# Spectral filters formed from sums and differences of matrices, on four quarters of TensorE

### What is the reference?

```python
U_plus  = irfft(Vf * rfft(u, n=4096))[:sl]            # 16 filters phi, u: (b, sl, 64)
U_minus = irfft(Vf * rfft(u * sgn, n=4096))[:sl] * sgn
out  = einsum('btkd,k,kde->bte', U_plus,  sigma ** 0.25, Mpp)
out += einsum('btkd,k,kde->bte', U_minus, sigma ** 0.25, Mpm)
out += sum(einsum('btd,de->bte', shift(u, i), Mu[i]) for i in range(3))
x = x + binary_conv3x3(group_norm(x))
t = x + attention(layer_norm(x))
t = t + selected_branch(out(layer_norm(t)))
```

### What was edited?

Frequencies f and f + 2048 have spectra whose parts from even r are the same and from odd r are opposite. The spectra are now stored as rows of even r (with the sum of plus and minus matrices, and taps 0 and 2: 54 rows from 0) and rows of odd r (with their difference, and tap 1: 51 rows from 64). From the ninth unit on, `kernel_unit_halves` forms for the lower 16 of 32 frequencies a sum part and a difference part, each with half the rows and half the columns, in two row halves of the array times two column groups. Filters are then low = sums + high, high = sums - high: ACT copies the first unit's parts and POOL mixes them; DVE copies one part of the second unit and mixes both. The negation in the doubling of xd moves from POOL to ACT. The spectra are stored with twelve DMAs instead of one. The first eight units are formed as before.

```diff
-SPLIT = 3 * ROWS
+SUMS, DIFF = 3 * (K + 2), 64
+SPLIT = DIFF + 3 * (K + 1)
...
+            def kernel_unit_halves(half, u, bank):
+                for q in range(8):
+                    for n in range(2):
+                        for part, rows in enumerate((slice(0, SUMS), slice(DIFF, SPLIT))):
+                            for g in range(2):
+                                last = nc.tensor.matmul(psum[g * C:(g + 1) * C, bank + part, q * C:(q + 1) * C].rearrange("p (s k f) -> p s k f", s=2, k=2),
+                                                        x_parts[rows, n, 8 * u + q, :],
+                                                        y_parts[rows, half, n, :, g, :].rearrange("p s (k f) -> p s k f", k=2)[:, :, :, 0:F2 // 2],
+                                                        start=n == 0, stop=n == 1)
+                last.then_inc(kern_done, 1)
...
 # TensorE, before products
-                    pe.wait_ge(xd_doubled, 4 * v)
+                    pe.wait_ge(xd_doubled, 2 * v)
+                    pe.wait_ge(xd_turned, 2 * v)
+                if k % 2 == 0 and h == 0 and v > 0:
+                    pe.wait_ge(gk_mixed, 2 * v)
-                    kernel_unit(half, 4 * (k % 2) + 2 * h + n, 4 + 2 * n)
+                    kernel_unit_halves(half, 4 * (k % 2) + 2 * h + n, 4 + 2 * n)
...
 # DVE, second unit of a half-step
+            def mix_unit(j, k, h):
+                half, u = (k // 2 + 1) % 2, 4 * (k % 2) + 2 * h + 1
+                dve.wait_ge(kern_done, UNITS + 16 * j + 4 * k + 2 * h + 2)
+                done = DVE_EARLY + 3 * (8 * j + 2 * k + h)
+                low, high, sums = gk_part(half, u, 0), gk_part(half, u, 1), unit_view(psum[:, 6, :])
+                nc.vector.tensor_copy(high, unit_view(psum[:, 7, :])).then_inc(kern_ready_dve, 1)
+                dve.wait_ge(kern_ready_dve, done + 1)
+                nc.vector.tensor_tensor(low, sums, high, ALU.add).then_inc(kern_ready_dve, 1)
+                dve.wait_ge(kern_ready_dve, done + 2)
+                nc.vector.tensor_tensor(high, sums, high, ALU.subtract).then_inc(kern_ready_dve, 1)
-                        copy_unit((k // 2 + 1) % 2, 4 * (k % 2) + 2 * h, UNITS + 16 * j + 4 * k + 2 * h, 4, (1,))
+                        mix_unit(j, k, h)
...
 # ACT, first unit, and the negation
+                    due(act, gk_mixed, 8 * j + 2 * k + h)
+                    nc.scalar.copy(unit_view(sums_raw[:, :]), unit_view(psum[:, 4, :])).then_inc(kern_ready, 1)
+                    nc.scalar.copy(gk_part(half, u, 1), unit_view(psum[:, 5, :])).then_inc(kern_ready, 1)
+            def turn_sign(j, k, h):
+                act.wait_ge(xd_ready, 8 * j + 2 * k + h + 1)
+                nc.scalar.activation(xd[0:C, k % 2, :, :, B + 16 * h:B + 16 * h + 16, :].rearrange("p s w b o -> p (s w) (b o)"),
+                                     xd[C:P, k % 2, :, :, 16 * h:16 * h + 16, :].rearrange("p s w b o -> p (s w) (b o)"),
+                                     ACT.Copy, scale=-1.0).then_inc(xd_turned, 1)
...
 # POOL
+            def mix_unit(v, h):
+                half, u = (v // 2 + 1) % 2, 4 * (v % 2) + 2 * h
+                pool.wait_ge(kern_ready, ACT_EARLY + 2 * (2 * v + h) + 2)
+                pool.wait_ge(xd_doubled, 2 * v + h + 1)
+                low, high, sums = gk_part(half, u, 0), gk_part(half, u, 1), unit_view(sums_raw[:, :])
+                nc.gpsimd.tensor_tensor(low, sums, high, ALU.add).then_inc(gk_raw, 1)
+                pool.wait_ge(gk_raw, 2 * v + h + 1)
+                nc.gpsimd.tensor_tensor(high, sums, high, ALU.subtract).then_inc(gk_mixed, 1)
```

More of the change, by code:

```diff
@@ L177, in tables @@
     rows = np.stack([np.stack([parts[Y_PARTS[n][at]] for n in range(2)], 2) for at in range(3)])
-    rows = (rows.view(np.uint32) >> 16).astype(np.uint16).reshape(3 * TAPS, VLO // 2 * 2 * 8 * F2)
-    t["tap_parts"] = np.ascontiguousarray(rows).view(np.float32)
+    placed = np.zeros((DIFF - 3 * K + 3,) + rows.shape[2:], dtype=np.float32)
+    for at in range(3):
+        placed[2 * at], placed[2 * at + 1], placed[DIFF - 3 * K + at] = rows[at, 0], rows[at, 2], rows[at, 1]
+    placed = (placed.view(np.uint32) >> 16).astype(np.uint16).reshape(len(placed), VLO // 2 * 2 * 8 * F2)
+    t["tap_parts"] = np.ascontiguousarray(placed).view(np.float32)
     mixer = np.zeros((P, 2, SPLIT + NM))
@@ L185, in tables @@
     for at in range(3):
-        mixer[p, 0, 2 * K * at + K * (p // C) + p % K] = 1
+        mixer[p, 0, K * at + p % K] = 1
+        mixer[p, 0, DIFF + K * at + p % K] = 1.0 - 2.0 * (p // C)
         for i in range(NM):
-            for tap in range(TAPS):
-                mixer[TAPS * i + tap, 1, 6 * K + TAPS * at + tap] = 1
+            for tap, row in ((0, 3 * K + 2 * at), (2, 3 * K + 2 * at + 1), (1, DIFF + 3 * K + at)):
+                mixer[TAPS * i + tap, 1, row] = 1
     mixer[p, 0, SPLIT + p % C // K] = 1
@@ L193, in tables @@
     third = np.zeros((P, 1))
-    third[4 * K:6 * K] = third[6 * K + 2 * TAPS:SPLIT] = 1
+    third[2 * K:3 * K] = third[3 * K + 4:SUMS] = third[DIFF + 2 * K:DIFF + 3 * K] = third[SPLIT - 1] = 1
     t["third_part"] = third
@@ L199, in tables @@
     t["channel_mean"] = (ch[:, None] == ch[None, :]) / (2 * B)
-    t["r_sign"] = ((-1.0) ** np.arange(P))[:, None]
+    t["r_even_odd"] = np.stack([np.arange(P) % 2 == 0, np.arange(P) % 2 == 1], 1)
     ind = np.array([[[float(R * i + 8 * g < T // f) for g in range(RG)] for f in FRACS] for i in range(P)])
@@ L265, in build @@
                 phi_spec = p0("phi_spec", [P, K, R])
-                phi_r = p0("phi_r", [P, VLO, 2, K])
+                phi_t = p0("phi_t", [P, VLO, K])
+                phi_r = p0("phi_r", [P, VLO, 2, 2, K])
                 dft_a = p0("dft_a", [P, P])
@@ L270, in build @@
                 channel_mean = p0("channel_mean", [P, P])
-                r_sign = p0("r_sign", [P, 1])
+                r_even_odd = p0("r_even_odd", [P, 2])
                 inside_rows = p0("inside_rows", [P, NM, RG])
@@ L302, in build @@
                 mix = p0("mix", [SPLIT, C * C])
-                filters = p0("filters", [6 * K, VLO // 2, 8 * F2])
-                y_all = p0("y_all", [SPLIT, VLO // 2, 2, 8 * F2], BF16)
+                filters = p0("filters", [P, VLO // 2, 8 * F2])
+                y_first = p0("y_first", [7 * K, VLO // 2, 8 * F2], BF16)
+                y_second = p0("y_second", [7 * K, VLO // 2, 8 * F2], BF16)
                 x_second = mats[0:SPLIT, 0:C * C // 2].bitcast(BF16)
@@ L331, in build @@
             dft_rv = p2("dft_rv", [P, 2, P])
+            sums_raw = p2("sums_raw", [P, C * 8])
         gk = (shared[:, :, :].rearrange("p k n -> p (k n)").rearrange("p (s n e) -> p s n e", s=2, e=C), gk_odd[:, :, :, :])
@@ L356, in build @@
         x_cast, x_removed, y_cast, y_removed = sem("x_cast"), sem("x_removed"), sem("y_cast"), sem("y_removed")
+        taps_stored = sem("taps_stored")
         y_stored, y_loaded = sem("y_stored"), [sem(f"y_loaded{k}") for k in range(2)]
@@ L378, in build @@
         r_done, xd_ready, kern_done, kern_ready = sem("r_done"), sem("xd_ready"), sem("kern_done"), sem("kern_ready")
-        xd_doubled = sem("xd_doubled")
-        kern_ready_dve = sem("kern_ready_dve")
+        xd_doubled, xd_turned = sem("xd_doubled"), sem("xd_turned")
+        kern_ready_dve, gk_raw, gk_mixed = sem("kern_ready_dve"), sem("gk_raw"), sem("gk_mixed")
         prod_done, pr_ready, turned, f2_done, zr_ready = (
@@ L435, in spec_rows, with gk_part, unit_view @@
             return slice(at * R, (at + 1) * R)
+        def gk_part(half, u, part):
+            return gk[half][:, :, :, 8 * u:8 * u + 8].rearrange("p s (k f) e -> p (s k) f e", k=2)[:, :, part * (F2 // 2):(part + 1) * (F2 // 2), :]
+        def unit_view(flat):
+            return flat.rearrange("p (e m f) -> p m f e", e=8, m=4)
         def x_bank(v, h, i):
@@ L483, in _ @@
             sp.drain().then_inc(phase0_over, 1)
-            sp.wait_ge(y_cast, 5)
-            sp.wait_ge(load_taps, 32)
-            sp.dma_start(y_dram.rearrange("p q n -> p (q n)"), y_all[:, :, :, :].rearrange("p q m n -> p (q m n)")).then_inc(y_stored, 16)
+            sp.wait_ge(y_cast, 4)
+            for n in range(2):
+                for at in range(3):
+                    part = y_first if Y_PARTS[n][at] == 0 else y_second
+                    for half in range(2):
+                        rows = slice(DIFF * half + K * at, DIFF * half + K * (at + 1))
+                        sp.dma_start(y_dram[rows, :, 8 * F2 * n:8 * F2 * (n + 1)], part[rows, :, :]).then_inc(y_stored, 16)
             def load_y(pair, half):
@@ L492, in load_y @@
                              y_dram[:, bass.ds(pair, 1), :].rearrange("p o n -> p (o n)")).then_inc(y_loaded[half], 16)
-            sp.wait_ge(y_stored, 16)
+            sp.wait_ge(y_stored, 16 * 12)
+            sp.wait_ge(taps_stored, 32)
             for pair in range(2):
@@ L687, in filters_r @@
                     vlo = 4 * n + m
-                    for at in range(3):
```

(76 more changed lines are left out.)

### What did one profiled run look like?

One profiled execution on the slowest core, in us unless ns is written; L12 is line 12 of the kernel. 1 busy time (PEld: TensorE's weight loads), 2 busy tenths in 40 slices (PEclk: granted clock), 3 DMA queues, 4 the chain that ended last, 5 costly groups with the idle time before them and its releaser, 6 DMA issues.

```text
span 1196.8 us, 33241 instructions
## 1 busy us (share of the span) xinstructions
PE 983.0 (82%) x13530; PEld 671.8 (56%) x13530; DVE 730.8 (61%) x1107; ACT 584.1 (49%) x906; POOL 508.4 (42%) x199
## 2 busy tenths in 40 slices
PE   1587788999999999986899999999999836845566
PEld 1464677777777777753666776776776512312222
DVE  4567879988989898864354555555555413533333
ACT  1037247777778777762465666666666500000000
POOL 2026216666666666671465666666665400000000
PEclk9897789999999999999899999999999968887777
DMA  8999715789889888966789777777777789999987
GB/s 232 224 240 212 226 55 157 193 225 234 219 219 238 221 229 213 226 155 165 157 238 235 200 184 200 185 196 187 197 187 190 178 252 367 392 382 360 345 341 297
DMA packets 176959, 273.97 MB, mean 229 GB/s; under 512 B 16708, under 2 KB 154452, under 8 KB 158036
## 3 DMA queue, kind: packets, MB, share of 16 engines
q1 hardware_dynamic: 171872, 244.12, 75.2%
q10 hardware_dynamic: 4978, 28.20, 6.1%
HBM read 152.07 MB, written 120.21 MB: 228 GB/s over the span
## 4 chain that ended last, share of the span: by engine, by line
PE 47%; DMA 34%; issue 5%; ACT 5%; DVE 5%; SPq 3%; POOL 0%; ACTq 0%; DVEq 0%
PE psum L891 11%; DMA res_odd<-t_store 10%; PE psum L747 9%; DMA t_store<-x 8%; DMA shared<-in_x 7%; PE psum L805 6%; PE psum L863 5%; PE psum L912 5%; DMA zv<-inv_r_store 4%; PE psum L776 3%; DMA out_dram<-res_odd 3%; PE psum L789 3%; PE psum L680 2%; ACT near L1347 2%; DMA spec_a_store<-spec_a 1%
## 5 line engine op out<-in xcount | busy, mean ns | idle before, releaser
L1524 POOL TENSOR_SCALAR xd<-xd 64x1024 f32<-64x1024 f32 x62 | 171.5, 2767 | 160.6 <-DVE xd L1208 160.6
L970 PE MATMUL psum<-zv,idft_v_crop 128*98 128x512 f32 x256 | 139.3, 709 | 90.7 <-DMA zv<-inv_r_store 90.7
L1506 POOL TENSOR_TENSOR u<-x,mean 98x2048 f32<-98x2048 f32 x32 | 115.9, 3621 | 107.6 <-DVE mean L1182 107.6
L970 PEld LDWEIGHTS psum<-zv,idft_v_crop 128*98 128x98 f32 x256 | 49.7, 200 | 181.2 <-issue 137.9
L1496 POOL TENSOR_TENSOR u<-u,rstd 98x2048 f32<-98x2048 f32 x32 | 115.9, 3622 | 79.6 <-DVE rstd L1173 79.6
L1208 DVE STREAM_TRANSPOSE xd<-psum 128x512 f32<-128x512 f32 x132 | 86.6, 696 | 96.1 <-PE psum L863 96.1
L805 PE MATMUL psum<-bits,conv_same 128*128 128x196 bf16 x768 | 139.3, 250 | 6.9 <-ACT convc L1376 6.7
L805 PE MATMUL psum<-near,conv_next 128*128 128x196 bf16 x768 | 138.9, 249 | 0.0
L776 PE MATMUL psum<-u,dft_a_crop 98*128 98x512 f32 x256 | 124.6, 611 | 16.2 <-ACT spec_a L1367 15.2
L747 PE MATMUL psum<-y_parts,x_parts 105*64 105x128 bf16 x4096 | 127.6, 220 | 2.4 <-issue 2.4
L747 PEld LDWEIGHTS psum<-y_parts,x_parts 105*64 105x64 bf16 x4096 | 119.5, 110 | 7.8 <-issue 6.9
(11 more groups left out here) (147 smaller groups left out, 1627.6 us busy)
## 6 DMA issues: line engine op xcount, KB each, us to landing
shared<-in_x SPq DMA_DIRECT2D x60, 784.0 KB
zv<-inv_r_store SPq DMA_DIRECT2D x16, 2048.0 KB, 38.5
spec_a_store<-spec_a SPq DMA_DIRECT2D x60, 512.0 KB, 9.2
sa<-spec_a_store SPq DMA_DIRECT2D x30, 1024.0 KB, 5.8
t_store<-x SPq DMA_DIRECT2D x32, 784.0 KB
inv_r_store<-zr_even SPq DMA_DIRECT2D x128, 128.0 KB, 2.9
inv_r_store<-zr_odd SPq DMA_DIRECT2D x128, 128.0 KB, 2.9
res_odd<-t_store SPq DMA_DIRECT2D x16, 784.0 KB
```

Of the source, the lines that this page charges most:

```text
L970: nc.tensor.matmul(psum[0:A, m % 8, :], idft_v_crop[:, n, :], zv[:, g, 8 * n:8 * n + 8, h, :], start=True, stop=True).then_inc(v_inverse, 1)
L1506: nc.gpsimd.tensor_tensor(u[0:A, (k - 2) % 4, :].rearrange("p (r d) -> p r d", d=C), x1[0:A, k % 2, :].rearrange("p (r d) -> p r d", d=C), ...
L1524: nc.gpsimd.tensor_scalar(xd[0:C, k % 2, :, :, B + 16 * h:B + 16 * h + 16, :].rearrange("p s w b o -> p (s w) (b o)"), xd[C:P, k % 2, :, : ...
```

### How long did it take before?

| | |
|---|---|
| median of 3 runs (lowest, highest) | 1220.3 us (1208.91, 1232.03) |
| profiled execution | 1198.59 us, span 1196.8 us |
| PE / PEld busy | 983.0 us (82%) / 671.8 us (56%) |
| DVE / ACT / POOL busy | 730.8 (61%) / 584.1 (49%) / 508.4 us (42%) |
| PE busy from 700 to 760 us | 59.77 of 60 us, granted clock 1.00 |
| PE, unit matmuls (L747) | 4096, 127.6 us busy |
| ACT, copy of 128x512 f32 (L1414) | mean 586 ns |
| POOL, negation of 64x1024 f32 (L1524) | mean 2767 ns |

### What was predicted before the run?

TensorE, over 98% busy, was taken to bound the 32 steps: units 0.75 us less, DVE's delay 0.3 and POOL's up to 0.1 more, so 5.90 falls to about 5.5 us, 60 x 0.4 = 24 us less: 1196 us, range 1165 to 1240.

### Faster or slower?

Slower: a run takes 11.4% more time than it did.

| | before | changed |
|---|---|---|
| median | 1218.14 us | 1347.33 us (1344.37 to 1365.51) |
| ratio | | 1.114, 95% interval 1.105 to 1.123 |
| span of the profiled execution | 1196.8 us | 1342.9 us |
| PE busy, matmuls | 983.0 us, 13530 | 1009.0 us, 17434 |
| first to last forward transform | 557.2 to 940.6 us | 557.4 to 1070.4 us |

The kernel became 11.4% slower. Ratios here compare undisturbed executions: one that took over 1.5% longer than the fastest of its kernel is left out. The 32 frequency steps, measured from the first to the last forward transform, went from 383.4 to 513.0 us: 129.6 us, as much as the medians differ. The profiled executions differ by 16 us more, in the last phase, which the change does not touch.

A forecast was written before the change was run, and what follows sets the result against it.

The forecast's parts named there:

- issue should allow it: TensorE's units in the 32 steps: instructions issue fast enough for 128 matmuls, streaming 0.85 us, estimated 1.15 us with pair overheads.
- the strongest way to the other side: Units' weight-load and matmul pairs stay at 25 to 30 ns: half-step 7.2 us or more, 1300 us; slower by over 2%: 0.15.
- The units on four quarters: TensorE's two filter units in a half-step: 128 matmuls of 64 columns take 1.15 us, 0.75 us less than 1.89.
- DVE's part: Second unit: three DVE operations in a row, 2.3 us with handovers, against 2.04 us to the products; delay about 0.3 us.
- POOL's part: POOL trades the 2.77 us negation for two mixes of about 1 us; can cost 0.1 more where step pairs turn over.
- the sum: Half-step in the 32 steps, at the full 2.4 GHz clock: from 5.90 to about 5.5 us, 24 us less over 60.

### Why was the prediction wrong?

The prediction was 1196 us, between 1165 and 1240; measured were 1347.33 us, a ratio of 1.114. The direction was wrong.

- **The main cause is the supply of instructions to TensorE, and the step that failed is "issue should allow it".** The prediction judged the issue of twice as many matmuls from a burst of 16 weight loads in 0.18 us. Such a burst says nothing of how fast the next instructions are fetched. TensorE's code in these steps is one long stretch without loops, brought in blocks of 256 instructions, 16 KB each, and each block's transfer starts only when TensorE has entered the block before. In the changed kernel it starts 2.1 us after that on average, lasts 1.07 us, and TensorE goes on 1.4 us later: on average a block that TensorE could run in less than about 4.6 us ends in a stop. Before, a half-step of 5.90 us took 304 instructions, so a block lasted 5.0 us, and idle "issue" time from 640 to 880 us was 0.8 us. Changed, it takes 432, and TensorE stood idle for 54 of those 240 us, in stops that mostly come 127 or 254 matmuls apart, often inside a unit, and end 1.2 to 1.6 us after a block has landed. With the added instructions alone, each unit matmul of the kernel before split in two and no mixing, the kernel took 1329.96 us where the kernel before took 1207.44 us. With the whole change but a quarter of the unit matmuls, each four times as wide (so that it forms other filters), it took 1233.26 us. Of the 129.6 us by which the 32 steps had grown from 383.4 to 513.0 us, 513.0 - 418.2 = 94.8 us went away with the instructions.
- The Trainium skill, in "Runtime: NRT & Kernel Launch", section "Instruction fetch mechanics", says that instructions are refilled in blocks of 256 while the current ones run, and that the cost of a block boundary is "mostly hidden". The block size agrees with the 30 more packets for 7680 more instructions, and the one block ahead with the times of the packets. That the cost is hidden holds for the kernel before, and for the changed one the measurement decides otherwise: stops of up to 4.1 us at boundaries.
- **The loss was named as the strongest way to the other side, with 1300 us, but by another mechanism.** It was to come from pairs of weight load and matmul that stay at 25 to 30 ns each. They did not: where no stop fell in, 128 pairs of 64 columns took 2.13 us on two column groups, 16.6 ns each, and 1.39 us on four quarters of the array, 10.9 ns each. What was added is idle time between blocks. That a loss near this size had been named is luck. In "TensorE: Matmul & The Clock Gate", section "Back-to-back issue gap", the Trainium skill gives a floor of about 25 ns from one matmul to the next for matmuls of up to 64 columns. Pairs on different parts of the array go below it here.
- **The units on four quarters gained, two thirds of the forecast.** Where no stop falls in, the two units of a half-step take 1.39 us (1.30 us with matmuls four times as wide), after 1.89 us before. Forecast were 1.15 us, a gain of 0.75 us instead of 0.50. By itself it would have been about 30 us in 60 half-steps.
- **DVE's part was right.** The prediction had the products wait 0.3 us for three DVE operations in a row. These take 0.69 us each; from the start of the inverse transform to the products it is 1.40 us instead of 1.02 us, 0.38 us later.
- **POOL's part was mis-sized.** Its two mixes were put at about 1 us each, and their delay at 0.1 us where a pair of steps turns over. They take 1.5 us each, and ACT's copy ahead of them 1.05 us in place of the 0.59 us of the copies before. In the kernel with a quarter of the unit matmuls TensorE mostly stood 2.1 us before the first products of a new pair of steps, once in four half-steps, and went on 0.21 us after POOL's last operation; in other half-steps it stood 0.3 us there, for DVE. That is 1.8 us more at each turnover, or 0.46 us for each half-step. It follows from the times in the trace; no run took it away. With DVE's 0.38 us it is more than the units gain: in a stretch of that kernel without stops at block ends, four half-steps took 24.99 us, where the kernel before needs 4 x 5.90 = 23.6 us, and as a whole it was 2.4% slower than before (1.8 to 2.9%). So by this estimate the change would not have paid even with instructions in time.
- **The clock was not in the sum.** It was taken as 2.4 GHz throughout. After a long stop it is down: from 721.89 to 725.60 us, after 3.26 us of standing, the granted clock is 0.50 and each transform takes 1.9 us instead of 1.02 us. From 640 to 880 us its mean is 0.90 against 1.00. While TensorE runs slower the next block is on its way, so some of this time would otherwise be idle; what the clock cost by itself was not measured.

### What carries over to other kernels?

Where TensorE's code runs unrolled, count its instructions for each stretch, weight loads too, beside the matmuls' time. Here the next 256 instructions were ready about 4.6 us after TensorE had entered the block before, 18 ns an instruction, so work cut into more and smaller matmuls gained nothing below that, however well they ran side by side. The sign in a trace is idle "issue" time at regular counts of instructions, in places where the program has no wait, with a packet of the instruction queue ending just before TensorE goes on. The queue itself looks idle (1.3% of the DMA engines' time). An operation moved off the engine that bounds a stage must be sized with its own access pattern, and looked at where it ends last: a wait that comes once in four rounds cost more here than one in every round.

### What was not expected of the hardware?

- Instructions were fetched one block ahead and no further: in the traces of all six kernels, from 640 to 880 us, one packet came for each block of 256, and none started over 0.2 us before TensorE entered the block before. On average 1.3 us (kernel before) to 2.3 us (half the unit matmuls) passed from there to its start, at most 7 us. It lasted about 1.0 us, and where TensorE stood, it went on 1.2 to 1.6 us after the packet's end. With the stores cut down and the DMA engines' share at 0.30 the wait for its start was still 1.9 us. What it consists of, no run shows.
- The kernel before had little to spare, with no sign of it in its times: TensorE was 99.6% busy from 640 to 880 us, in blocks of 5.0 us. With the same 304 instructions in a half-step, the changed kernel with half the unit matmuls had stops of up to 3.6 us at the ends of blocks.
- POOL takes 1.5 us for an addition of 128x512 elements that DVE does in 0.69 us.
- Four quarters of the array took 128 pairs of 64 columns in 1.39 us, where two column groups with the full rows took 64 pairs of 128 columns in 1.89 us.
